# A first layer's residual added by TensorE and moved by ScalarE instead of added by VectorE

## The chip, the core and the metric

The kernel runs on one core of one Trainium2 chip. Five engines work side by side, each through its own queue of instructions in order: TensorE (PE, matmuls, with its weight loads as PEld), VectorE (DVE), ScalarE (ACT), GpSimd (POOL) and SyncE (SP, which here only issues transfers). They wait for one another through semaphores. The metric is the time of one execution on the device in microseconds (us), the median of several runs. The clock of TensorE has two levels, 1.2 and 2.4 GHz; the trace shows the granted share of the higher one.

## The reference

Two layers work on x, 8 images of 192 channels and 128 by 128 pixels in float32. Each adds to x a function of its group-normalised input (32 groups):

```python
x = x + _L0_conv_ref(_gn(x), L0_conv_w_qkv, L0_conv_w_dw, L0_conv_w_proj, L0_conv_temperature)
x = x + _L1_conv_ref(_gn(x), L1_conv_conv1_w, ...)
```

Only the first layer is touched. It makes q, k and v by a 1x1 convolution (192 to 576 channels) and a 3x3 depthwise convolution, normalises q and k, forms for each of 4 heads a 128 by 128 matrix of attention over image columns, applies its softmax to v, and projects the result by a 1x1 convolution `w_proj` (192 to 192). The residual of the title is the `x +` behind that projection; its sum, x1, is stored to HBM, and the mean and variance of its groups are taken for the second layer.

## The kernel before

The first layer is `layer0`. An image is cut into 16 chunks of 8 rows (1024 pixels). The attention of an image needs the whole image, so the work on two images runs together: a body (`body(head, tail, nxt, old)`) takes image `head` through its convolutions and Gram products chunk by chunk, and in the same chunk does attention and projection of image `tail`, the one before; it also takes the statistics of image `nxt`, and finishes the statistics of image `old`. There are 8 bodies, for images 0 to 7 as head (the first has no tail, the last no next image), and behind them a closing pass, `last`, which does the 16 chunks of attention and projection of image 7. Bodies 2 to 6 are one loop, the others are written out. "Image 5" below means the body in which image 5 is head.

Each engine's order in a chunk is written out by hand. TensorE (lines 456 to 501) goes: attention (L382) and Gram products of the first unit (L340), norms (L326), transposes (L348), the 1x1 products of the next chunk (L312, L318), then `project_a` for both halves of the chunk (L392: 128 of the 192 output channels, 2 times 512 pixels, in two accumulating matmuls each), then the Gram products of the second unit, its transposes and norms, a convolution of v by band matrices (L367), `project_b` (L403: the other 64 channels, the two halves side by side in one bank, four matmuls), and the rest. The Gram products wait for VectorE's taps. VectorE (lines 905 to 942) does the eight outer taps of the depthwise convolution (L781) in two units of 16 instructions, and between them the residual of the chunk before:

```python
dve.tensor_tensor(v, pP[(3 * i + j) % 2][:], v, ALU.add).then_inc(added, 1)
```

`v` is the slice of rA (128 channels) or rB (the other 64, two halves on 128 partitions) that a transfer has loaded with x, in two slots each, and `pP` are two banks of PSUM that take the three projection results in turn. The sum replaces x in place. `take_stats1` (L804, L806) takes the statistics of the sums, which releases the store. SyncE (lines 242 to 257) loads rA and rB for the next chunk (L218, L221), spreads v by 16 small transfers (L239), and stores the sums (L227, L230); a slot is loaded again only when its store has ended. ScalarE (lines 675 to 726) moves TensorE's results out of PSUM (L564, L620, L606, L611), scales the centre tap with which VectorE's taps begin (L574), and squares (L656) for the norms.

TensorE's norm sums at the end of an image (`sum_norms`, L424) use one of the two banks of the projection.

Of the kernel before, what the change touches and what calls it, by code (L numbers as in the profile page):

```python
# [41 lines left out]
NCH = H // R  # L42
# [34 lines left out]
def layer0(nc, ctx, B, x, x1, ident, groups, w_qkv, w_dw, w_proj, temp, qk_rows, row_band, gn1):  # L77
# [120 lines left out]
    with nc.Block() as block:  # L198
# [99 lines left out]
        def _(pe):  # L298
# [87 lines left out]
            def project_a(b, i, j, src=o):  # L386
                g = b * NCH + i
                pe.wait_ge(o_moved, g * 4 + 3 + j)

                at_least(pe, added, g * 3 + j - 1)  # L390
                for p in range(2):
                    mm = pe.matmul(pP[(3 * i + j) % 2][:], wp[:, p, 0:CA], src[:, p, j * 512:(j + 1) * 512],  # L392
                                   start=(p == 0), stop=(p == 1))
                mm.then_inc(proj_done, 1)

            def project_b(b, i, src=o):
                g = b * NCH + i
                pe.wait_ge(o_moved, g * 4 + 4)

                at_least(pe, added, g * 3 + 1)  # L400
                for p in range(2):
                    for j in range(2):
                        mm = pe.matmul(pP[(3 * i + 2) % 2][CB * j:CB * j + CB], wp[:, p, CA:C], src[:, p, j * 512:(j + 1) * 512],  # L403
                                       start=(p == 0), stop=(p == 1), skip_group_check=True)
                mm.then_inc(proj_done, 1)

            def group_sum(b, n, sv, at):

# [8 lines left out]

            def sum_norms(b):
                pe.wait_ge(n_taken, b + 1)
                for c in range(4):  # L420
                    for h in range(2):
                        for j in range(4):
                            m = 32 if c < 3 else 24
                            mm = pe.matmul(pP[0][32 * j:32 * j + m, 0:W], eye[:, 32 * c + 2 * j:32 * c + 2 * j + m], nsq[:, h, :],  # L424
                                           start=(c == 0 and h == 0), stop=(c == 3 and h == 1), skip_group_check=True)
                mm.then_inc(n_summed, 1)
# [99 lines left out]
        def _(act):  # L526
# [87 lines left out]
            def move_o(b, i, p, j, banks=(pO,), dst=(o,)):  # L614
                at = (b * NCH + i) * 4 + 2 * p + j

                if p == 0 and j == 0:
# [2 lines left out]
                act.activation(dst[i % len(dst)][:, p, j * 512:(j + 1) * 512], banks[(4 * i + 2 * p + j) % len(banks)][:],  # L620
                               ACT.Copy).then_inc(o_moved, 1)

            def move_sum(n, at):

                act.wait_ge(v_turned, at + 1)
                act.activation(gt[:, 2 + n, :], pV[:, 0:2], ACT.Copy).then_inc(v_moved, 1)
# [48 lines left out]
            def body(head, tail, nxt, old):  # L675
                for i in range(NCH):
# [22 lines left out]
                        move_o(tail, i, 1, 1)  # L699
                    if b2 is not None:  # L700
                        scale_centre(b2, i2, 0)
                    if i == NCH - 2 and nxt is not None:
                        move_sum(0, group_turn(head, 0, False))
                    square(head, i, 1, 0)
# [14 lines left out]
                    if b2 is not None:  # L719
                        move_y(b2, i2, 3)  # L720
                        scale_centre(b2, i2, 1)
                    if i == NCH - 1:
                        root_norms(head)
                    move_v(head, i, 1)
# [2 lines left out]

            def last(b, old):
                finish(None, b, old)
                for i in range(NCH):  # L730
                    for p in range(2):
                        for j in range(2):
                            move_o(b, i, p, j, last_banks, last_o)
                for n in range(2):
                    move_sum(n, group_turn(b, n, True))
                group_root(group_turn(b, 1, True), g1_a)
# [16 lines left out]
        def _(dve):  # L753
# [14 lines left out]
            def depthwise(b, i, u, between={}):  # L768
# [3 lines left out]
                for k, (dh, dw) in enumerate(TAPS):  # L772
# [3 lines left out]
                    for j, t in enumerate(UNITS[u]):  # L776
# [5 lines left out]
                                                 scalar=wdw[:, t, 3 * dh + dw:3 * dh + dw + 1], in1=out, op0=ALU.mult,  # L782
                                                 op1=ALU.add).then_inc(taps, 1)
                        n = n + 1

            def add_a(b, i):
                g = b * NCH + i
                dve.wait_ge(r_in[i % 2], 48 * (b * (NCH // 2) + i // 2 + 1))
                for j in range(2):
                    dve.wait_ge(proj_done, g * 3 + j + 1)  # L790
                    v = rA[:, i % 2, j * 512:(j + 1) * 512]
                    dve.tensor_tensor(v, pP[(3 * i + j) % 2][:], v, ALU.add).then_inc(added, 1)

            def add_b(b, i):
                g = b * NCH + i
                dve.wait_ge(proj_done, g * 3 + 3)
                v = rB[:, i % 2, :]
                dve.tensor_tensor(v, pP[(3 * i + 2) % 2][:], v, ALU.add).then_inc(added, 1)

            def take_stats1(b, i):  # L800
                g = b * NCH + i
# [103 lines left out]
            def body(head, tail, nxt, old):  # L905
                turns = [group_turn(head, n, False) for n in range(2)]
                for i in range(NCH):
                    first, second = {}, {}
                    if i and tail is not None:
                        first = {4: [(add_a, (tail, i - 1))]}  # L910
                    elif tail is not None:
                        first = {5: [(take_norms, (tail,))], 7: [(take_sums, (tail,))]}
                        second = {2: [(take_logits, (tail,))], 4: [(scale_weights, (tail,))]}
                        if old is not None:
                            first[4] = [(add_a, (old, NCH - 1))]
                            second[3] = [(gn1_part, (old, 1))]
                            second[6] = [(gn1_part, (old, 2))]
                    depthwise(head, i, 0, first)
                    if i == 0 and old is not None:
                        add_b(old, NCH - 1)  # L920
                        take_stats1(old, NCH - 1)
                        gn1_part(old, 0)
                    if i == 0 and tail is not None:
                        invert_norms(tail)
                    if nxt is not None:
                        for c in STATS[i][:-1]:
                            take_stats(nxt, c)
                    if i and tail is not None:
                        add_b(tail, i - 1)
                        take_stats1(tail, i - 1)  # L930
                    if nxt is not None and i == NCH - 2:
                        gn0_part(nxt, 0, turns)
                    if nxt is not None and i == NCH - 1:
                        gn0_part(nxt, 2, turns)
                    depthwise(head, i, 1, second)
                    if nxt is not None and i == NCH - 2:
                        gn0_part(nxt, 1, turns)
                    if nxt is not None:
                        for c in STATS[i][-1:]:
                            take_stats(nxt, c)  # L940

            def last(b, old):
                if old is not None:
                    add_a(old, NCH - 1)
                take_norms(b)
                take_sums(b)
                if old is not None:
                    add_b(old, NCH - 1)
                    take_stats1(old, NCH - 1)
                    gn1_part(old, 0)  # L950
                invert_norms(b)
# [4 lines left out]
                if old is not None:  # L956
                    gn1_part(old, 2)
                for i in range(NCH):
                    add_a(b, i)
                    add_b(b, i)  # L960
                    take_stats1(b, i)
                for part in range(3):
                    gn1_part(b, part)
# [988 lines left out]
```

## Time and profile before

| what | value |
|---|---|
| runs | 8678.82, 8671.41, 8652.48 us; median 8671.41 |
| profiled execution, and its span | 8653.73 us, 8652.2 us |
| mean granted clock of TensorE | 0.918 |
| TensorE busy | 7622.8 us, 88% |
| VectorE busy | 6949.3 us, 80% |
| ScalarE busy | 3743.2 us, 43% |
| first layer | from the start to about 6018 us |

The page of the profile has the busy time of each engine, then the span in 40 slices of some 216 us with the busy tenths of each; the first layer takes the first 28. Busy time of TensorE is modelled from pipelined records, so it can be busy without being full. The windows give the same for chosen stretches; timelines give rows in order of time, with the idle time before a row in brackets and what ended it; the list of waits sums these.

A float32 matmul leaves two records in the trace, so `x8` is four matmuls.

### The profile page before, as it was taken

How to read it: one execution, taken by the hardware profiler on the slowest of the kernel's cores; microseconds unless marked ns; L12 is line 12 of the kernel's file. 1: busy time of each engine (PE TensorE's matmuls, PEld its weight loads, DVE VectorE, ACT ScalarE, POOL GpSimd, SP SyncE). 2: the span in 40 equal slices, each digit the busy share in tenths (PEclk: the TensorE clock that was granted, in tenths of full speed). 3: DMA queues.
4: the chain of work that ended last, by engine and by line, in shares of the span. 5: the costliest groups of instructions: out<-in, count | busy, mean ns of one | idle time of the engine just before them, and what ended most of it. 6: DMA issues, size and time to landing. Idle time of an engine off the chain costs nothing. (4 is left out here: it accounts for less than half of the span.)

```text
span 8652.2 us, 134672 instructions
## 1 busy us (share of the span) xinstructions
PE 7622.8 (88%) x49332; PEld 4427.6 (51%) x49332; DVE 6949.3 (80%) x6438; ACT 3743.2 (43%) x5933; POOL 436.6 (5%) x774
## 2 busy tenths in 40 slices
PE   5888999999999999999999999998888839787676
PEld 3555555555555555555555555664332314476222
DVE  6998999999899899999989989993366557433444
ACT  2444444444444444444444444443777732232000
POOL 0000000000000000000000000000112210000000
PEclk9999999999999999999999999998766669898888
DMA  4112321322222232222222222215556535565999
GB/s 110 57 49 60 90 85 60 96 86 82 73 86 86 66 90 86 75 81 86 85 72 85 86 70 68 68 56 157 141 145 162 131 82 130 117 88 77 349 355 349
DMA packets 520298, 947.22 MB, mean 109 GB/s; under 512 B 120461, under 2 KB 312382, under 8 KB 499902
## 3 DMA queue, kind: packets, MB, share of 16 engines
q1 hardware_dynamic: 446526, 666.31, 28.2%
q0 software_dynamic: 52224, 172.28, 6.9%
q10 hardware_dynamic: 20992, 101.20, 2.9%
q8 instruction: 351, 5.75, 0.3%
q14 instruction: 205, 1.68, 0.1%
HBM read 586.86 MB, written 285.47 MB: 101 GB/s over the span
## 5 line engine op out<-in xcount | busy, mean ns | idle before, releaser
L781 DVE SCALAR_TENSOR_TENSOR dwo<-y,wdw,dwo 128x1016 f32<-128x1016 f32 (+1 forms) x4096 | 4903.9, 1273 | 94.3 <-ACT dwo L574 94.3
L312 PE MATMUL py<-xA,wqA 128*128 128x512 f32 (+1 forms) x2720 | 1286.0, 595 | 67.6 <-ACT yn L602 27.5
L367 PEld LDWEIGHTS pV<-band,yv 128*128 128x128 f32 x9216 | 1204.4, 191 | 184.3 <-issue 134.0
L367 PE MATMUL pV<-band,yv 128*128 128x192 f32 (+2 forms) x9216 | 1238.1, 293 | 29.1 <-ACT vT L606 27.0
L564 ACT ACTIVATE y<-py 128x512 f32<-128x512 f32 (+1 forms) x1088 | 565.6, 570 | 1037.2 <-PE py L318 1037.0
L318 PE MATMUL py<-xB,wqB 64*128 64x512 f32 (+2 forms) x2720 | 762.2, 622 | 0.0
L340 PE MATMUL pS<-dwo 64*128 64x128 f32 x8192 | 581.0, 297 | 167.3 <-DVE dwo L781 167.3
L312 PEld LDWEIGHTS py<-xA,wqA 128*128 128x128 f32 x2720 | 468.1, 194 | 502.2 <-issue 398.4
L656 ACT ACTIVATE sq<-dwo 128x1024 f32<-128x1024 f32 x512 | 540.0, 1055 | 360.3 <-DVE dwo L781 186.5
L340 PEld LDWEIGHTS pS<-dwo 64*128 64x128 f32 x8192 | 532.5, 205 | 293.7 <-DVE dwo L781 256.5
L1802 PE MATMUL pp<-ct,w2s 96*128 96x512 f32 x768 | 439.9, 734 | 225.1 <-DMA pxA<-x 224.3
L574 ACT ACTIVATE dwo<-y,wdw 128x1024 f32<-128x1024 f32 x512 | 559.0, 1145 | 0.0
L382 PEld LDWEIGHTS pO<-aT,vT 128*48 128x48 f32 x7520 | 395.0, 124 | 270.3 <-issue 259.7
L382 PE MATMUL pO<-aT,vT 128*48 128x128 f32 x7520 | 514.5, 280 | 11.5 <-ACT o L620 5.6
L611 ACT ACTIVATE vT<-pV 128x512 f32<-128x512 f32 x256 | 153.0, 598 | 836.5 <-PE pV L367 836.5
L318 PEld LDWEIGHTS py<-xB,wqB 64*128 64x128 f32 x2720 | 219.1, 188 | 481.9 <-issue 478.2
L392 PE MATMUL pP<-o,wp 128*128 128x512 f32 x960 | 446.2, 606 | 0.0
L1818 DVE TENSOR_TENSOR pxA<-pp,pxA 128x512 f32<-128x512 f32 x256 | 177.1, 692 | 328.8 <-PE pp L1802 328.8
L1802 PEld LDWEIGHTS pp<-ct,w2s 96*128 96x128 f32 x768 | 174.9, 235 | 489.5 <-issue 443.9
L348 PE MATMUL pV<-eye,dwo 128*128 128x128 f32 x2048 | 340.9, 290 | 2.9 <-ACT vT L606 2.9
L326 PE MATMUL pS<-sq,qkmask 128*32 128x256 f32 x4096 | 330.0, 394 | 7.7 <-ACT sq L656 7.7
L620 ACT ACTIVATE o<-pO 128x512 f32<-128x512 f32 x459 | 274.4, 598 | 142.9 <-PE pO L382 142.3
(210 smaller groups left out, 7825.1 us busy)
## 6 DMA issues: line engine op xcount, KB each, us to landing
rA<-x_in SPq DMA_DIRECT2D x138, 512.0 KB, 4.4
x<-rA SPq DMA_DIRECT2D x128, 512.0 KB, 2.9
fxA<-x SPq DMA_DIRECT2D x128, 512.0 KB, 4.1
pxA<-x SPq DMA_DIRECT2D x64, 1024.0 KB, 27.4
out<-pxA ACTq DMA_DIRECT2D x64, 1024.0 KB, 9.7
yv<-yn SPq DMA_DIRECT2D x2016, 32.0 KB, 1.9
xA<-x_in SPq DMA_DIRECT2D x112, 512.0 KB, 3.9
sA<-x_in POOLq DMA_DIRECT2D x112, 512.0 KB, 3.9
```

The lines of the kernel that those rows point to most:

```text
L312: pe.matmul(py[m][:, 0:k * W], wqA[:, t * 128:t * 128 + 128], xA[s][:, (r0 - first) * W:(r0 - first + k) * W], start=True, stop=False)
L318: pe.matmul(py[m][:, 0:k * W], wqB[half, t * 128:t * 128 + 128], xB[s][half, c:c + k * W], start=False, stop=True).then_inc(y_done, 1)
L340: pe.matmul(pS[a][:, u * W:(u + 1) * W], dwo[64 * a:64 * a + 64, tq, r, :], dwo[64 * a:64 * a + 64, tk, r, :], start=(first and r == 0), s ...
L348: mm = pe.transpose(pV[:, r * 128:(r + 1) * 128], dwo[:, UNITS[u][0], 4 * h + r, :], eye[:])
L367: mm = pe.matmul(pV[:, at:at + part.stop - part.start], block[:, dw:dw + W], band[:, n, dw, part], start=(c == 0 and dw == 0 and part.stop ...
L382: mm = pe.matmul(out[64 * a:64 * a + HC, r * W:(r + 1) * W], vT[:, R * i + 4 * j + r, 2 * p + a, :], aT[:, 2 * p + a, :], start=True, stop ...
L392: mm = pe.matmul(pP[(3 * i + j) % 2][:], wp[:, p, 0:CA], src[:, p, j * 512:(j + 1) * 512], start=(p == 0), stop=(p == 1))
L564: act.activation(y[:, t, r0:r0 + k, :], py[n % 2][:, 0:k * W], ACT.Copy).then_inc(y_moved, 1)
L574: act.activation(dwo[:, t], y[:, t, 1:R + 1, :], ACT.Copy, scale=wdw[:, t, 4:5]).then_inc(centre, 1)
L656: act.activation(sq[:], dwo[:, UNITS[u][k]].rearrange("p r w -> p (r w)"), ACT.Square).then_inc(sq_ready, 1)
L781: dve.scalar_tensor_tensor(out=out, in0=y[:, t, dh:dh + R, lo + dw - 1:hi + dw - 1], scalar=wdw[:, t, 3 * dh + dw:3 * dh + dw + 1], in1=ou ...
L1802: pe.matmul(ps[(PIECES * i + k) % BANKS][:], w[:, m, :], ct[:, s, j * 512:(j + 1) * 512], start=True, stop=True).then_inc(done, 1)
```

## The change

The three residual adds of a chunk leave VectorE. TensorE's projection groups stay open and are ended by one more matmul each, whose weights are the identity `eye` and whose moving operand is the loaded x in rA or rB; so the bank then holds the sum. ScalarE moves the sum from the bank over x (`add_a`, `add_b`), and `added` is counted there. TensorE, instead of VectorE, waits for the load (`r_in`), ahead of the first identity matmul of a chunk. VectorE keeps the statistics, which wait for `added` as before. `sum_norms` waits for the move that frees its bank. In the closing pass ScalarE's loop runs one chunk longer, since it now follows the projection.

```diff
+                    pe.matmul(pP[(3 * i + j) % 2][:], wp[:, p, 0:CA], src[:, p, j * 512:(j + 1) * 512],
+                              start=(p == 0), stop=False)
+                if j == 0:
+                    pe.wait_ge(r_in[i % 2], 48 * (b * (NCH // 2) + i // 2 + 1))
+                pe.matmul(pP[(3 * i + j) % 2][:], eye[:], rA[:, i % 2, j * 512:(j + 1) * 512], start=False,
+                          stop=True).then_inc(proj_done, 1)
...
+                pe.matmul(pP[(3 * i + 2) % 2][:], eye[:], rB[:, i % 2, :], start=False, stop=True,
+                          skip_group_check=True).then_inc(proj_done, 1)
...
             def sum_norms(b):
                 pe.wait_ge(n_taken, b + 1)
+                at_least(pe, added, (b - 1) * NCH * 3 + 3 * NCH - 1)
...
+            def add_a(b, i, j):
+                act.wait_ge(proj_done, (b * NCH + i) * 3 + j + 1)
+                act.activation(rA[:, i % 2, j * 512:(j + 1) * 512], pP[(3 * i + j) % 2][:], ACT.Copy).then_inc(added, 1)
+
+            def add_b(b, i):
+                act.wait_ge(proj_done, (b * NCH + i) * 3 + 3)
+                act.activation(rB[:, i % 2, :], pP[(3 * i + 2) % 2][:], ACT.Copy).then_inc(added, 1)
...
                     if b2 is not None:
                         scale_centre(b2, i2, 0)
+                    if tail is not None:
+                        add_a(tail, i, 0)
+                        add_a(tail, i, 1)
                     if i == NCH - 2 and nxt is not None:
                         move_sum(0, group_turn(head, 0, False))
                     square(head, i, 1, 0)
...
                         scale_centre(b2, i2, 1)
+                    if tail is not None:
+                        add_b(tail, i)
...
-                for i in range(NCH):
+                for i in range(NCH + 1):
                     for p in range(2):
                         for j in range(2):
-                            move_o(b, i, p, j, last_banks, last_o)
+                            if i < NCH:
+                                move_o(b, i, p, j, last_banks, last_o)
+                        if i:
+                            add_a(b, i - 1, p)
+                    if i:
+                        add_b(b, i - 1)
...
-                dve.wait_ge(r_in[i % 2], 48 * (b * (NCH // 2) + i // 2 + 1))
-                for j in range(2):
-                    dve.wait_ge(proj_done, g * 3 + j + 1)
-                    v = rA[:, i % 2, j * 512:(j + 1) * 512]
-                    dve.tensor_tensor(v, pP[(3 * i + j) % 2][:], v, ALU.add).then_inc(added, 1)
...
-                        first = {4: [(add_a, (tail, i - 1))]}
...
-                        add_b(tail, i - 1)
                         take_stats1(tail, i - 1)
...
                 for i in range(NCH):
-                    add_a(b, i)
-                    add_b(b, i)
                     take_stats1(b, i)
```

On TensorE, in a chunk of a middle body, between the last attention products of the chunk (L382) and the Gram products of the second unit (L340), before:

```order
L382 MATMUL pO<-aT,vT 48x128 x7
L392 MATMUL pP1<-o,wp 128x512 [waits added,o_moved]
L392 MATMUL pP1<-o,wp 128x512
L392 MATMUL pP0<-o,wp 128x512 [waits added,o_moved]
L392 MATMUL pP0<-o,wp 128x512
L340 MATMUL pS0<-dwo 128x128 [waits taps]
```

and now:

```order
L382 MATMUL pO<-aT,vT 48x128 x7
L392 MATMUL pP1<-o,wp 128x512 [waits added,o_moved]
L392 MATMUL pP1<-o,wp 128x512
L396 MATMUL pP1<-rA,eye 128x512 [waits r_in1]
L392 MATMUL pP0<-o,wp 128x512 [waits added,o_moved]
L392 MATMUL pP0<-o,wp 128x512
L396 MATMUL pP0<-rA,eye 128x512
L340 MATMUL pS0<-dwo 128x128 [waits taps]
```

Each bank gets a third matmul, on rA, and the first of them brings the wait for the load. The same happens once more behind L403, now L406, with rB.

On ScalarE, in a chunk of a body, around the scaled centre of the next chunk's first unit (L574, now L579) and the squares of the second (L656, now L669), before:

```order
L620 ACTIVATE o<-pO 128x512 [waits av_done]
L574 ACTIVATE dwo<-y,wdw 128x1024 [waits y_moved,v_turned,sq_used]
L574 ACTIVATE dwo<-y,wdw 128x1024 [waits y_moved]
L656 ACTIVATE sq<-dwo 128x1024 [waits sq_used,taps]
L606 ACTIVATE vT<-pV 128x4x2x16 [waits v_turned]
L656 ACTIVATE sq<-dwo 128x1024 [waits sq_used]
```

and now:

```order
L625 ACTIVATE o<-pO 128x512 [waits av_done]
L579 ACTIVATE dwo<-y,wdw 128x1024 [waits y_moved,v_turned,sq_used]
L579 ACTIVATE dwo<-y,wdw 128x1024 [waits y_moved]
L630 ACTIVATE rA<-pP1 128x512 [waits proj_done]
L630 ACTIVATE rA<-pP0 128x512 [waits proj_done]
L669 ACTIVATE sq<-dwo 128x1024 [waits sq_used,taps]
L611 ACTIVATE vT<-pV 128x4x2x16 [waits v_turned]
L669 ACTIVATE sq<-dwo 128x1024 [waits sq_used]
```

The two moves of rA stand behind the scaled centre and ahead of the square, and wait for TensorE's projection of the same chunk; the move of rB stands further down.

## Rows read from the trace of the kernel before

**Rows 1.** The page, parts 1 and 2: busy us, share, count; tenths by slice.

```profile
PE 7622.8 (88%) x49332; PEld 4427.6 (51%) x49332; DVE 6949.3 (80%) x6438; ACT 3743.2 (43%) x5933; POOL 436.6 (5%) x774
...
PE   5888999999999999999999999998888839787676
...
DVE  6998999999899899999989989993366557433444
...
PEclk9999999999999999999999999998766669898888
```

**Rows 2.** Windows: stretch, length, busy (count) by engine, clock, DMA share, GB per second.

```profile
3932.24:4323.03 390.79, 379.85 (x2738) 228.44 (x2737) 390.79 (x370) 189.06 (x307) 14.62 (x27) 1.00 0.28 86
5215.27:5766.99 551.72, 547.38 (x3954) 329.93 (x3953) 542.51 (x495) 270.62 (x443) 0.00 (x0) 1.00 0.23 69
5862.00:6005.00 143.00, 143.00 (x1213) 81.33 (x1210) 58.19 (x91) 36.51 (x62) 0.00 (x0) 1.00 0.47 155
```

**Rows 3.** Timeline of TensorE, image 4: start, length, work, count, idle before.

```profile
3523.44 2.06 PE L340 MATMUL pS<-dwo 64*128 64x128 f32 x32 [1.04 <-DVE dwo L781]
...
3562.13 3.70 PE L392 MATMUL pP<-o,wp 128*128 128x512 f32 x8
3566.86 2.06 PE L340 MATMUL pS<-dwo 64*128 64x128 f32 x32 [1.03 <-DVE dwo L781]
```

**Rows 4.** Timeline of TensorE, then of VectorE, image 7, two chunks.

```profile
5440.55 3.70 PE L392 MATMUL pP<-o,wp 128*128 128x512 f32 x8
5444.18 2.06 PE L340 MATMUL pS<-dwo 64*128 64x128 f32 x32
...
5446.75 0.64 PE L326 MATMUL pS<-sq,qkmask 128*32 128x256 f32 x8
...
5486.62 2.06 PE L340 MATMUL pS<-dwo 64*128 64x128 f32 x32
...
5443.38 9.61 DVE L781 SCALAR_TENSOR_TENSOR dwo<-y,wdw,dwo 128x1016 f32<-128x1016 f32 x8 [0.71 <-ACT dwo L574]
```

**Rows 5.** Timeline of VectorE, image 4: the adds and what follows them.

```profile
3578.01 1.30 DVE L792 TENSOR_TENSOR rA<-pP,rA 128x512 f32<-128x512 f32 x2
3579.21 9.62 DVE L781 SCALAR_TENSOR_TENSOR dwo<-y,wdw,dwo 128x1016 f32<-128x1016 f32 x8
3588.72 0.70 DVE L798 TENSOR_TENSOR rB<-pP,rB 128x512 f32<-128x512 f32 x1
3589.32 1.30 DVE L804 BATCH_NORM_STATS2 bn<-rA 128x6 f32<-128x512 f32 x2
```

**Rows 6.** Timeline of TensorE, closing pass, one chunk.

```profile
5882.64 1.98 PE L392 MATMUL pP<-o,wp 128*128 128x512 f32 x4
...
5886.44 1.99 PE L392 MATMUL pP<-o,wp 128*128 128x512 f32 x4
5888.36 1.94 PE L403 MATMUL pP<-o,wp 128*64 128x512 f32 x8
5890.12 1.92 PE L382 MATMUL py<-aT,vT 128*48 128x128 f32 x32
```

**Rows 7.** Waits of TensorE, 800 to 5862 us: total, times, longest; one timeline row.

```profile
PE pS L340 <- DVE dwo L781: 92.9, 79, 3.8
...
3611.60 3.54 PE L340 MATMUL pS<-dwo 64*128 64x128 f32 x32 [2.11 <-DVE dwo L781]
```

**Rows 8.** The page, part 5, ScalarE: work, count, busy us, mean ns, idle before.

```profile
L656 ACT ACTIVATE sq<-dwo 128x1024 f32<-128x1024 f32 x512 | 540.0, 1055 | 360.3 <-DVE dwo L781 186.5
...
L620 ACT ACTIVATE o<-pO 128x512 f32<-128x512 f32 x459 | 274.4, 598 | 142.9 <-PE pO L382 142.3
```

**Rows 9.** Timeline of SyncE, two issues; the page, part 6: us to landing last.

```profile
3217.46 0.35 SPq L218 DMA_DIRECT2D rA<-x_in  x1
...
5877.81 0.33 SPq L218 DMA_DIRECT2D rA<-x_in  x1
...
rA<-x_in SPq DMA_DIRECT2D x138, 512.0 KB, 4.4
```

More of the change, by code:

```diff
@@ L391, in project_a @@
                 for p in range(2):
-                    mm = pe.matmul(pP[(3 * i + j) % 2][:], wp[:, p, 0:CA], src[:, p, j * 512:(j + 1) * 512],
-                                   start=(p == 0), stop=(p == 1))
-                mm.then_inc(proj_done, 1)
+                    pe.matmul(pP[(3 * i + j) % 2][:], wp[:, p, 0:CA], src[:, p, j * 512:(j + 1) * 512],
[4 more added lines that the diff above has]
+                          stop=True).then_inc(proj_done, 1)
             def project_b(b, i, src=o):
@@ L402, in project_b @@
                     for j in range(2):
-                        mm = pe.matmul(pP[(3 * i + 2) % 2][CB * j:CB * j + CB], wp[:, p, CA:C], src[:, p, j * 512:(j + 1) * 512],
-                                       start=(p == 0), stop=(p == 1), skip_group_check=True)
-                mm.then_inc(proj_done, 1)
+                        pe.matmul(pP[(3 * i + 2) % 2][CB * j:CB * j + CB], wp[:, p, CA:C], src[:, p, j * 512:(j + 1) * 512],
+                                  start=(p == 0), stop=False, skip_group_check=True)
+                pe.matmul(pP[(3 * i + 2) % 2][:], eye[:], rB[:, i % 2, :], start=False, stop=True,
+                          skip_group_check=True).then_inc(proj_done, 1)
             def group_sum(b, n, sv, at):
@@ L784, in depthwise @@
                         n = n + 1
-            def add_a(b, i):
-                g = b * NCH + i
-                dve.wait_ge(r_in[i % 2], 48 * (b * (NCH // 2) + i // 2 + 1))
-                for j in range(2):
-                    dve.wait_ge(proj_done, g * 3 + j + 1)
-                    v = rA[:, i % 2, j * 512:(j + 1) * 512]
-                    dve.tensor_tensor(v, pP[(3 * i + j) % 2][:], v, ALU.add).then_inc(added, 1)
[L794 to L798, printed above, removed]
             def take_stats1(b, i):
@@ L908, in body @@
                     first, second = {}, {}
-                    if i and tail is not None:
-                        first = {4: [(add_a, (tail, i - 1))]}
-                    elif tail is not None:
+                    if i == 0 and tail is not None:
                         first = {5: [(take_norms, (tail,))], 7: [(take_sums, (tail,))]}
@@ L914, in body @@
                         if old is not None:
-                            first[4] = [(add_a, (old, NCH - 1))]
                             second[3] = [(gn1_part, (old, 1))]
@@ L919, in body @@
                     if i == 0 and old is not None:
-                        add_b(old, NCH - 1)
                         take_stats1(old, NCH - 1)
@@ L942, in last @@
             def last(b, old):
-                if old is not None:
-                    add_a(old, NCH - 1)
                 take_norms(b)
@@ L947, in last @@
                 if old is not None:
-                    add_b(old, NCH - 1)
                     take_stats1(old, NCH - 1)
```

## The prediction

> **What bounds the kernel now.** I read the page first: TensorE is busy 7622.8 us (88%) and VectorE 6949.3 us (80%), and both stand at 8 or 9 tenths through the first 28 slices, the first layer [rows 1]. Two engines that both look full cannot be told apart there, so I cut the layer into stretches with the windows [rows 2]. In nine chunks of image 5 (390.79 us, 43.42 us each) VectorE is busy 390.79 us: it never stops. TensorE is busy 379.85 us. In thirteen chunks of image 7, where no next image's statistics are taken, the chunk falls to 551.72 / 13 = 42.44 us, and now VectorE has 9.2 us free and TensorE 4.3 us. In the closing pass TensorE is busy without a gap, 143.00 of 143.00 us, and VectorE for 58.19.
>
> The timelines tell who waits for whom. In a middle image TensorE waits once in each chunk, 1.03 us before the Gram products of the second unit, for VectorE's taps; the distance of two such rows is 3566.86 - 3523.44 = 43.42 us [rows 3]. In image 7 that wait is gone: the projection runs straight into the Gram products, the period is 5486.62 - 5444.18 = 42.44 us, and it is VectorE that waits 0.71 us, for ScalarE's scaled centre, which follows TensorE's products [rows 4]. So TensorE's own chain takes 42.44 us a chunk and VectorE's 43.42 us: VectorE sets the pace of the middle images, but TensorE stands only 0.98 us behind it. That small number decides this case.
>
> **What it takes from VectorE.** Three adds per chunk. Two of them last from 3578.01 to the next start at 3579.21, 0.60 us each, and the third from 3588.72 to 3589.32, 0.60 us [rows 5]. That is 1.80 us of 43.42, so VectorE's own chunk becomes 41.62 us. Statistics and taps stay.
>
> **What it gives to TensorE.** Three matmuls of 512 columns with the identity. No row shows this one, but the projection beside it has the same form, 128 by 128 weights and 512 float32 columns. Four of those take 5444.18 - 5440.55 = 3.63 us up to the next work [rows 4]; a group of two takes 5888.36 - 5886.44 = 1.92 us [rows 6]. The difference, 1.71 us, is two more matmuls within a running group: 0.855 us each. Bounds for the price: 1.92 / 2 = 0.96 us where each carries its share of a group's start, and nothing where TensorE had room inside its busy time. I take 0.855, because the first two identity matmuls stand inside a running group and the third is followed by work of its own full shape. Three make 2.57 us a chunk, and TensorE's chunk becomes 42.44 + 2.57 = 45.01 us, against 41.62 for VectorE. The bound changes hands.
>
> **What goes with VectorE's lateness.** From 800 to 5862 us, images 1 to 7, TensorE waited 92.9 us for the taps in 79 places [rows 7]. After 13 of these places (chunks 2 and 14 of images 1 to 6, chunk 15 of image 7) the Gram products also ran slow, at the lower clock: 3.54 us after a wait of 2.11 us [rows 7], against 2.06 us in the ordinary chunk [rows 4]; 13 times 1.48 makes 19.2 us. With TensorE later by 2.57 us and VectorE shorter by 1.80 us I take all 112.1 us as returned. What is late next is TensorE itself.
>
> **What costs nothing, and its cover.** ScalarE gets three moves of 0.60 us [rows 8], 1.8 us a chunk; it is busy 189.06 of 390.79 us [rows 2], so there is room in sum. Their place in its queue matters more. The two first moves stand ahead of the squares that TensorE's norm products need. Those products start 5446.75 - 5444.18 = 2.57 us after the projection's end [rows 4]; the second move and the square behind it take 0.60 + 1.06 = 1.66 us [rows 8], which leaves 0.9 us of cover. If that cover went wholly, the price would be at most the two moves, 1.2 us a chunk. The third move falls under the convolution that follows it on TensorE.
>
> TensorE's new wait, for the loaded input, has all the rest of TensorE queued behind it. The load for the next chunk is issued at 3217.46 and takes 4.4 us [rows 9]; the projection that uses it comes most of a 43 us chunk later. In the closing pass it is closest: issued at 5877.81 [rows 9], landed by 5882.2 or, with its two small parts, about 5884; the projection starts at 5882.64 and would come to the identity 1.92 us later, at 5884.56 [rows 6]. The longer chunk and the earlier statistics (one behind the last move, where an add and three stood) widen that. I count nothing. VectorE's statistics now wait for ScalarE's move; behind them stand the taps of the second unit, but VectorE has 45.01 - 41.62 = 3.4 us free in each chunk. SyncE's queue keeps its order.
>
> **The sum.** Images 1 to 7 have 7 x 16 = 112 chunks with a projection: 112 x 2.57 = +287 us. In the closing pass TensorE has no gap, so everything adds: two matmuls at 0.855 and the third, which follows half-width products and is followed by half-width ones, as a group of its own with the 0.2 us that a group of two shows beyond 2 x 0.855 [rows 6]: 2.77 us, 16 times, +44 us. Returned: -112 us. Together +219 us. The profiled execution took 8653.7 us: 8873 us. The median of the runs, 8671.4, lies 17.7 us above it and would give 8891. The four timings of one kernel scatter over 26 us, so I forecast 8880 us, between the two.
>
> A rule of the Trainium skill speaks for another result. Its page "Perfetto Trace Analysis", section "Identifying the Most-Contended Engine", says that occupancy is a fair measure for VectorE but that matmul busy time is not one for TensorE, and that the engine with the highest occupancy should be relieved first; the section "Optimizing Scalar/DVE Operations" adds that work of a full VectorE may go to ScalarE. By that, the full VectorE sets the time, and the first rival below is the result; the trace agrees on VectorE in image 5 and not on the room of TensorE, which image 7 denies.
>
> **The rivals.** *TensorE has room, and the kernel gets faster.* The records of matmuls overlap, so a busy TensorE need not be a full one. Then the identity hides in the stream, the waits at the second Gram in images 1 to 6 and at the end of image 7 go, and the time is 8654 - 112 = 8541 us. It decides where an identity matmul costs less than 112 / 384 = 0.29 us. For it: VectorE without any gap [rows 2]. Against it: in image 7 VectorE had slack, and the chunk still stood at 42.44 us with TensorE's gaps at 4.3 us of 551.72; and 0.29 is a third of what a matmul of this shape adds.
>
> *No change.* The same room, but only in part: an identity at about 0.3 us, 8654 us. No row of 512 columns is near it.
>
> *ScalarE's queue stalls TensorE as well.* The moves in front of the squares, should the 0.9 us not hold: 112 x 1.2 = 134 us more, about 9010 us, and anything between. Against it: the cover, and that the squares need nothing of the third move.
>
> *The load is late.* TensorE asks for it earlier than VectorE did. In the closing pass, 16 waits of up to 2 us: 30 us more, 8910 us. Against it: the margin grows with the chunk.
>
> **How the numbers follow.** Forecast as worked out 0.80, ScalarE's stall 0.09, the late load 0.03, faster 0.05, no change 0.03. The first three are slower: 0.92. A difference under 0.3% (26 us) counts as no change. The range: below, the sum of 8873 less 38 us, which is 0.1 us for each of the 384 matmuls whose price no row shows directly: 8835. Above, from 8891, the upper price of 0.96 (384 x 0.105 = 40 us) and a part of a stall, 8950. It leaves out the two rivals of room and the full stall.
>
> **What would show it.** Right: rows of the identity in TensorE's timeline, two for each matmul as the projection has them (8 for four [rows 4]), 0.43 us apart; a chunk of about 45.0 us in all images from 1 on, the same in the middle images as in image 7; no wait of the Gram products for taps; gaps on VectorE of some 3 us a chunk before its taps, put down to ScalarE's scaled centre; a closing pass some 44 us longer without a gap on TensorE. Wrong: a chunk of 43 us or less, norm products that wait for the squares, or identity rows that wait for a transfer.

## The result and the profile after

The changed kernel takes 8861.61 us (median of 4 runs, 8843.42 to 8867.25) against 8672.78 us for the kernel before on the same chip. The ratio is 1.0218, with a 95% interval of 1.0196 to 1.0241: slower by 189 us. The forecast was 8880 us, with a range of 8835 to 8950 us. The profiled execution took 8864.0 us, its span is 8862.2 us.

The page of the changed kernel, parts 1 and 2, answers [rows 1]:

```profile
PE 7911.1 (89%) x50100; PEld 4547.1 (51%) x50100; DVE 6735.6 (76%) x6054; ACT 3948.1 (45%) x6317; POOL 435.0 (5%) x774
...
PE   5888999999999999999999999999888838788666
...
DVE  7998998999899899899989988881255666433343
...
PEclk9999999999999999999999999999766769898788
```

TensorE has 768 more instructions (two records for each of 384 identity matmuls) and 288 us more of busy time; VectorE has 214 us less, ScalarE 205 us more. The shares alone (TensorE 88 to 89%) hardly move, although the kernel is 2% longer. As before, the windows say more. This is image 5 (nine chunks), image 7 (thirteen chunks) and a piece of the closing pass, with the columns of [rows 2]:

```profile
4023.78:4427.82 404.04, 402.40 (x2792) 238.81 (x2790) 376.44 (x344) 203.06 (x334) 14.56 (x27) 1.00 0.29 83
5345.37:5930.63 585.26, 580.92 (x4033) 345.02 (x4031) 520.48 (x456) 292.39 (x482) 0.00 (x0) 1.00 0.22 65
6060.00:6200.00 140.00, 140.00 (x988) 72.15 (x985) 23.36 (x36) 47.76 (x80) 0.00 (x0) 1.00 0.39 128
```

In image 5 the chunk is now 404.04 / 9 = 44.89 us, where [rows 2] had 43.42 us; in image 7 it is 585.26 / 13 = 45.02 us, where it was 42.44. The two stretches used to differ by VectorE's lateness, and now they are the same within 0.13 us. In image 5 it was VectorE that had no gap. Now TensorE is busy for 402.40 of 404.04 us and VectorE has 27.6 us free. The bound has changed hands.

The timeline of TensorE in image 5 shows the new rows (L396 and L408, two records for each matmul) and the chunk around them (start, length, work, count, idle before):

```profile
4104.10 1.13 PE L408 MATMUL pP<-rB,eye 128*128 128x512 f32 x2
4105.06 4.74 PE L367 MATMUL pV<-band,yv 128*128 128x192 f32 x36
4113.57 2.06 PE L340 MATMUL pS<-dwo 64*128 64x128 f32 x32
...
4126.65 1.98 PE L392 MATMUL pP<-o,wp 128*128 128x512 f32 x4
4128.47 1.02 PE L396 MATMUL pP<-rA,eye 128*128 128x512 f32 x2
4129.33 1.88 PE L392 MATMUL pP<-o,wp 128*128 128x512 f32 x4
4131.05 1.02 PE L396 MATMUL pP<-rA,eye 128*128 128x512 f32 x2
4132.00 2.06 PE L340 MATMUL pS<-dwo 64*128 64x128 f32 x32
4134.57 0.64 PE L326 MATMUL pS<-sq,qkmask 128*32 128x256 f32 x8
4138.70 0.64 PE L326 MATMUL pS<-sq,qkmask 128*32 128x256 f32 x8
4139.52 4.84 PE L367 MATMUL pV<-band,yv 128*128 128x192 f32 x36 [0.18 <-ACT vT L611]
...
4158.46 2.06 PE L340 MATMUL pS<-dwo 64*128 64x128 f32 x32
```

Read the starts, since the lengths overlap. The first identity holds the engine from 4128.47 to 4129.33, 0.86 us. The Gram products at 4132.00 have no wait in brackets any more, where [rows 3] had 1.03 us for the taps. The norm products follow 2.57 us after the Gram products, as in [rows 4], and have no wait for the squares. The only gap of the chunk is 0.18 us ahead of the convolution, and it was there before. From one first Gram row to the next, 4158.46 - 4113.57 = 44.89 us.

The same chunk on VectorE:

```profile
4112.56 13.16 DVE L804 SCALAR_TENSOR_TENSOR dwo<-y,wdw,dwo 128x1016 f32<-128x1016 f32 x11
4125.64 1.28 DVE L788 BATCH_NORM_STATS2 bn<-sA 128x6 f32<-128x512 f32 x2
4126.83 0.68 DVE L789 BATCH_NORM_STATS2 bn<-sB 128x6 f32<-128x512 f32 x1
4129.47 19.12 DVE L804 SCALAR_TENSOR_TENSOR dwo<-y,wdw,dwo 128x1016 f32<-128x1016 f32 x16 [1.96 <-ACT dwo L579]
4148.51 1.28 DVE L813 BATCH_NORM_STATS2 bn<-rA 128x6 f32<-128x512 f32 x2
4150.90 0.69 DVE L815 BATCH_NORM_STATS2 bn<-rB 128x6 f32<-128x512 f32 x1 [1.11 <-ACT rB L634]
```

VectorE now waits twice in a chunk: 1.96 us for ScalarE's scaled centre, and 1.11 us for ScalarE's third move. Both are slack of an engine that is early. The sums over 800 to 6225 us (total, times, longest) say the same of the whole stretch; the second line is the closing pass alone:

```profile
DVE dwo L804 <- ACT dwo L579: 256.4, 105, 5.9
DVE bn L813 <- ACT rA L630: 137.5, 16, 12.4
DVE bn L815 <- ACT rB L634: 126.8, 103, 1.6
```

And this is a chunk of the closing pass on TensorE, to be read beside [rows 6]:

```profile
6063.66 1.98 PE L392 MATMUL pP<-dwo,wp 128*128 128x512 f32 x4
6065.48 1.02 PE L396 MATMUL pP<-rA,eye 128*128 128x512 f32 x2
6066.44 1.08 PE L382 MATMUL pO<-aT,vT 128*48 128x128 f32 x16
...
6071.09 1.94 PE L406 MATMUL pP<-dwo,wp 128*64 128x512 f32 x8
6072.96 1.13 PE L408 MATMUL pP<-rB,eye 128*128 128x512 f32 x2
6074.02 1.08 PE L382 MATMUL py<-aT,vT 128*48 128x128 f32 x16
```

### The profile page after: what moved, and what is told of

Its sections match the earlier page's. It is cut to its first block and busy times, and to the rows that moved or that the text cites. A ratio compares the mean times of both kernels' runs of the same rounds, so it can differ in the third digit from the quotient of the medians.

```text
span 8862.2 us, 136322 instructions
## 1 busy us (share of the span) xinstructions
PE 7911.1 (89%) x50100; PEld 4547.1 (51%) x50100; DVE 6735.6 (76%) x6054; ACT 3948.1 (45%) x6317; POOL 435.0 (5%) x774
## 5 line engine op out<-in xcount | busy, mean ns | idle before, releaser
L312 PE MATMUL py<-xA,wqA 128*128 128x512 f32 (+1 forms) x2720 | 1282.5, 594 | 70.4 <-ACT yn L607 27.6
L669 ACT ACTIVATE sq<-dwo 128x1024 f32<-128x1024 f32 x512 | 539.6, 1054 | 197.9 <-PE pS L326 171.7
L340 PE MATMUL pS<-dwo 64*128 64x128 f32 x8192 | 559.6, 289 | 74.1 <-DVE dwo L804 74.1
L340 PEld LDWEIGHTS pS<-dwo 64*128 64x128 f32 x8192 | 512.0, 199 | 195.0 <-DVE dwo L804 167.5
L579 ACT ACTIVATE dwo<-y,wdw 128x1024 f32<-128x1024 f32 x512 | 558.3, 1143 | 0.0
L382 PEld LDWEIGHTS pO<-aT,vT 128*48 128x48 f32 x7520 | 394.5, 124 | 271.0 <-issue 260.4
L382 PE MATMUL pO<-aT,vT 128*48 128x128 f32 x7520 | 514.8, 280 | 11.5 <-ACT o L625 5.6
L392 PE MATMUL pP<-o,wp 128*128 128x512 f32 x960 | 464.5, 606 | 0.0
L348 PEld LDWEIGHTS pV<-eye,dwo 128*128 128x128 f32 x2048 | 217.5, 142 | 227.6 <-issue 206.6
```

Of the source, the lines that this page charges most:

```text
L312: pe.matmul(py[m][:, 0:k * W], wqA[:, t * 128:t * 128 + 128], xA[s][:, (r0 - first) * W:(r0 - first + k) * W], start=True, stop=False)
L340: pe.matmul(pS[a][:, u * W:(u + 1) * W], dwo[64 * a:64 * a + 64, tq, r, :], dwo[64 * a:64 * a + 64, tk, r, :], start=(first and r == 0), s ...
L348: mm = pe.transpose(pV[:, r * 128:(r + 1) * 128], dwo[:, UNITS[u][0], 4 * h + r, :], eye[:])
L382: mm = pe.matmul(out[64 * a:64 * a + HC, r * W:(r + 1) * W], vT[:, R * i + 4 * j + r, 2 * p + a, :], aT[:, 2 * p + a, :], start=True, stop ...
L579: act.activation(dwo[:, t], y[:, t, 1:R + 1, :], ACT.Copy, scale=wdw[:, t, 4:5]).then_inc(centre, 1)
L669: act.activation(sq[:], dwo[:, UNITS[u][k]].rearrange("p r w -> p (r w)"), ACT.Square).then_inc(sq_ready, 1)
```

## The experiments

Two theories stand against each other. The first: TensorE's chain sets the pace as soon as the identities are in it, so they are the whole loss, and VectorE's relief is worth only the waits that go. The other: the loss comes from ScalarE's moves and the handing over between three engines. The first two kernels complete a square: with and without identities on TensorE, with VectorE's adds or with ScalarE's moves.

### Without the identities

```diff
                 for p in range(2):
-                    pe.matmul(..., start=(p == 0), stop=False)
-                pe.matmul(pP[(3 * i + j) % 2][:], eye[:], rA[...], start=False, stop=True).then_inc(proj_done, 1)
+                    mm = pe.matmul(..., start=(p == 0), stop=(p == 1))
+                mm.then_inc(proj_done, 1)
```

(The same in `project_b`; the wait for the load stays, ahead of the projection.)

> The changed kernel without the three identity matmuls; ScalarE still moves the three banks and VectorE still only takes statistics (the residual is left out of the result). Theory 1, TensorE's chain sets the pace and the identities are the whole loss: the chunk falls from 45.0 to 42.3-42.45 us, no wait for the taps comes back, since VectorE stands at 41.6 us, and the closing pass gives back 2.9 us a chunk: 8862 - 112 x 2.58 - 16 x 2.9 = about 8527 us, and not above 8560 (the kernel before less the 112 us of its waits). Rival A, the loss is ScalarE's three moves in its queue and the handing over between engines: the chunk stays near 45 us and the time near 8862 us. Shared cause: in between, with waits of TensorE's norm products on the squares.

Measured: 8519.61 us, ratio to the kernel before 0.9835 (0.9805 to 0.9864). The windows of eight chunks of image 5 and thirteen of image 7:

```profile
3844.49:4183.05 338.56, 337.09 (x2434) 203.05 (x2432) 334.49 (x306) 179.79 (x297) 12.97 (x24) 1.00 0.30 88
5091.98:5643.69 551.71, 547.37 (x3954) 329.94 (x3952) 519.14 (x456) 291.09 (x482) 0.00 (x0) 1.00 0.24 69
```

The chunk is 338.56 / 8 = 42.32 us in image 5 and 551.71 / 13 = 42.44 us in image 7. ScalarE does all its moves here (291.09 us busy in image 7, 292.39 in the changed kernel), and the time is 342 us lower than that of the changed kernel. The moves cost nothing; the identities are the loss.

### The identities beside VectorE's adds

```diff
 # the kernel before, with project_a and project_b of the changed kernel:
+                pe.matmul(pP[(3 * i + j) % 2][:], eye[:], rA[...], start=False, stop=True).then_inc(proj_done, 1)
 # and VectorE as it was:
                     dve.tensor_tensor(v, pP[(3 * i + j) % 2][:], v, ALU.add).then_inc(added, 1)
```

> The kernel before, its three VectorE adds and its ScalarE as they are, with the three identity matmuls of the changed kernel added to TensorE (the residual is counted twice). Theory 1: VectorE at 43.4 us a chunk is hidden behind TensorE at 45.0 us, so the time is that of the changed kernel, 8862 us (8845 to 8885), and TensorE waits for no taps: the relief of VectorE is worth nothing once the identities are there. Rival B, VectorE's relief still gives back the 112 us of waits beside the identities: without it 8862 + 112 = 8974 us. Rival A, ScalarE's moves are part of the loss: without them clearly under 8862 us.

Measured: 8894.22 us (8848.51 to 8914.56), ratio 1.0259 (1.0220 to 1.0298). That is above the expected 8845 to 8885 us, so the stretches have to be looked at. First image 5 (nine chunks) and image 7 (thirteen), then the second layer of this kernel, and then the second layer of the changed kernel:

```profile
4021.00:4425.00 404.00, 402.36 (x2792) 238.64 (x2792) 392.42 (x371) 187.93 (x307) 14.60 (x27) 1.00 0.28 83
5340.03:5925.28 585.25, 580.92 (x4032) 344.84 (x4030) 543.63 (x495) 270.62 (x443) 0.00 (x0) 1.00 0.22 65
...
6218.70:8889.70 2671.00, 2048.24 (x9092) 1001.20 (x9092) 1280.86 (x831) 966.02 (x1285) 255.48 (x433) 0.77 0.65 175
```

```profile
6223.20:8862.20 2639.00, 1999.04 (x9092) 992.96 (x9092) 1281.01 (x831) 961.25 (x1285) 253.28 (x433) 0.79 0.65 177
```

In the first layer the two kernels are the same: 404.00 and 404.04 us for nine chunks, 585.25 and 585.26 us for thirteen, and the layer ends at 6218.7 and 6223.2 us. VectorE carries its adds (392.42 us busy for 376.44) inside the time it has free. The 32 us lie in the second layer, which no edit here touches, and there the granted clock is 0.77 for 0.79. So the expectation holds for the layer that was changed: once TensorE is bound, taking 1.8 us a chunk from VectorE is worth nothing.

The square, by image. A stretch runs from the first Gram products of an image to those of the next; the last one ends with the last TensorE instruction of the first layer:

```
us                        before    changed   no identity   identity and adds
image 1                    727.7      751.6         710.8               751.6
image 4                    730.7      750.9         709.8               751.1
image 6                    727.7      749.4         706.9               747.8
image 7, closing pass      839.6      919.7         836.4               919.7
end of the first layer    6015.9     6223.2        5889.7              6218.7
```

From the end row come the two terms of the change: the identities cost 6223.2 - 5889.7 = +333.5 us, and VectorE's relief without them gives 5889.7 - 6015.9 = -126.2 us. Their sum is the +207.3 us between the first two columns. A few microseconds of both are not the change's: image 0's first Gram products, ahead of which no chunk is projected, start at 121.9, 120.0, 118.1 and 117.3 us in the four kernels. Counted from there, the identities cost 331.5 us and VectorE's relief gives 122.4, together +209.1 us.

### Half an identity

```diff
-                pe.matmul(pP[...][:], eye[:], rA[:, i % 2, j * 512:(j + 1) * 512], start=False, stop=True)
+                pe.matmul(pP[...][:, 0:256], eye[:], rA[:, i % 2, j * 512:j * 512 + 256], start=False, stop=True)
```

(The same in `project_b`. The projection's own matmul carries the stop mark again, as in the kernel before.)

> The changed kernel with each identity matmul over the first 256 of its 512 columns (the residual of the other half is left out). Theory 1 with the price in the columns streamed: each identity costs 0.43 us instead of 0.86 us, the chunk is 43.7 us, the closing chunk 10.8 us, and the time 8862 - 112 x 1.28 - 16 x 1.4 = about 8696 us (8685 to 8715); VectorE at 41.6 us stays hidden. Rival C, the price is one of starting a matmul or of its weights: unchanged, near 8862 us. Rival A: unchanged too, and the chunk stays at 45.0 us.

Measured: 8705.67 us, ratio 1.0039 (1.0019 to 1.0059). Image 5, eleven chunks, and image 7, thirteen:

```profile
3802.07:4281.82 479.75, 477.75 (x3413) 291.74 (x3411) 461.48 (x420) 247.19 (x408) 17.83 (x33) 1.00 0.30 85
5216.21:5784.82 568.61, 564.27 (x4032) 344.83 (x4030) 520.48 (x456) 291.07 (x482) 0.00 (x0) 1.00 0.23 67
```

The chunk is 43.61 us in image 5 and 43.74 us in image 7. Without identities it was 42.32 and 42.44, with whole ones 44.89 and 45.02: half the columns, half the price (1.28 to 1.30 us a chunk), with as many matmuls. The price here is in the columns, not in starting a matmul.

### One of the three adds, and only where VectorE is late

```diff
+                if residual:            # images 1 to 6
+                    pe.wait_ge(r_in[i % 2], ...)
+                    mm = pe.matmul(pP[(3 * i + 2) % 2][:], eye[:], rB[:, i % 2, :], start=False, stop=True, ...)
 ...
-                        add_b(tail, i - 1)
+                        if nxt is None:
+                            add_b(tail, i - 1)
```

(ScalarE moves that bank in the place where the changed kernel does; the adds into rA stay on VectorE, and rB gets a semaphore of its own.)

> The kernel before with one of the three adds of a chunk moved, the half-width one (rB), to TensorE's identity and ScalarE's move, and only in images 1 to 6, where VectorE is late; image 7 and the closing pass as before. Theory 1, the pace is the later of the two chains: TensorE 42.3 + 0.9 to 1.0 = 43.2 to 43.3 us, VectorE 43.42 - 0.60 = 42.8 us, so the chunk goes from 43.42 to 43.2-43.3 us, the wait of 1.03 us for the taps shrinks to under 0.3 us, and most of the 12 slow Gram groups go: 96 x 0.15 + 12 x 1.48 = about 30 us, 8640 us (8625 to 8660). Rival D, the two engines are coupled by their handing over and every identity adds to the chunk in full: 8673 + 96 x 0.86 = 8755 us. Rival E, nothing changes: 8673 us.

Measured: 8625.67 us, ratio 0.9956 (0.9938 to 0.9973): faster by 39 us. In the traces, counted from image 0's first Gram products, the first layer is 31 us shorter. Eight chunks of image 5:

```profile
3902.27:4247.79 345.52, 344.05 (x2453) 206.09 (x2449) 344.74 (x323) 171.20 (x281) 12.97 (x24) 1.00 0.30 86
```

TensorE's waits for the taps from 800 to 5788 us (total, times, longest):

```profile
PE pS L341 <- DVE dwo L792: 5.4, 6, 3.8
```

The chunk is 345.52 / 8 = 43.19 us, and both engines are full: TensorE with its 42.32 plus one identity of 0.86, VectorE with 344.74 of 345.52 us. Of the 92.9 us of waits in [rows 7] 5.4 are left. The same edit that loses 189 us as three adds in every image gains 39 us as one add in six images, because the pace is that of the later chain, and TensorE stood only a microsecond behind.

### Two more moves on ScalarE

```diff
                 v = rA[:, i % 2, j * 512:(j + 1) * 512]
+                for n in range(2 * j):
+                    act.activation(v, pP[(3 * i + j) % 2][:], ACT.Copy).then_inc(once, 1)
+                    act.wait_ge(once, (b * NCH + i) * 2 + n + 1)
                 act.activation(v, pP[(3 * i + j) % 2][:], ACT.Copy).then_inc(added, 1)
```

> The changed kernel in which ScalarE carries out the second of its three moves three times over (each copy waiting for the one before it), ahead of the squares for TensorE's norm products. It measures the cover that the prediction put at 0.9 us: in the trace of the changed kernel the square ends at 4704.99 us and the norm products start at 4705.91 us. Two more copies are 1.2 to 1.5 us a chunk. Theory 1 with that cover: TensorE's norm products now wait for the squares 0.3 to 0.6 us, the chunk goes from 44.9-45.0 to 45.2-45.6 us, and the time to 8862 + 112 x 0.3 to 0.6 = 8895 to 8930 us. Rival F, there is no cover and ScalarE's queue already set the pace: 112 x 1.35 = 150 us more, about 9010 us. Rival G, ScalarE's place has no bearing at all: 8862 us.

Measured: 8920.69 us, ratio 1.0306 (1.0270 to 1.0342). TensorE and ScalarE in image 5:

```profile
4025.65 2.06 PE L341 MATMUL pS<-dwo 64*128 64x128 f32 x32
4028.61 0.64 PE L327 MATMUL pS<-sq,qkmask 128*32 128x256 f32 x8 [0.32 <-ACT sq L674]
...
4027.01 0.60 ACT L635 ACTIVATE rA<-pP 128x512 f32<-128x512 f32 x1
4027.50 1.05 ACT L674 ACTIVATE sq<-dwo 128x1024 f32<-128x1024 f32 x1
```

And ScalarE's square in the changed kernel, whose Gram products start at 4132.00 in the timeline above:

```profile
4132.60 1.05 ACT L669 ACTIVATE sq<-dwo 128x1024 f32<-128x1024 f32 x1
```

The square now starts 4027.50 - 4025.65 = 1.85 us after the Gram products. In the changed kernel that is 0.60 us, so the two copies delay it by 1.25 us. The norm products come 2.96 us after the Gram products instead of 2.57, that is 0.39 us later, and now they wait for the square. The cover is 1.25 - 0.39 = 0.86 us; the prediction had 0.9. The chunk is 45.28 us for 44.89. So ScalarE's queue would have been a stall a little further on, and the two moves of the change stay just inside its cover.

### The residual added by the transfer itself

If VectorE is late by a microsecond and TensorE has no room, the add must go to a third place.

```diff
 # TensorE without identities; ScalarE moves into rA, rB; SyncE loads no input there; GpSimd:
+                pool.wait_ge(added, g * 3 + 2)
+                pool.dma_start(rA[:, s, :], img(x, b)[...], accum_op=ALU.add).then_inc(r_in[s], 16)
 # ScalarE, ahead of a chunk's first move:
+                at_least(act, x1_out[i % 2], 48 * (b * (NCH // 2) + i // 2))
 # VectorE takes the chunk's statistics inside the second unit's taps:
+                        second = {2: [(take_stats1, (tail, i - 1))]}
```

(GpSimd issues the loads for the next image's statistics in between.)

> The residual is added by neither TensorE nor VectorE: ScalarE moves the projection into rA and rB as in the changed kernel, and a transfer issued by GpSimd adds the input onto it there (in place of the load of the input that SyncE issued); VectorE takes the chunk's statistics later, in the second unit's taps. Theory 1: TensorE stays at 42.3-42.44 us a chunk, VectorE at 41.6 us, the waits for the taps and the slow Gram groups go, and the closing pass gets only the last transfer behind it, 5 to 10 us: about 8667 - 112 + 8 = 8563 us (8530 to 8590), chunk 42.3-42.44 us. Rival H, the adding transfers are so slow that the statistics, the stores and the loads queued behind them on SyncE come late: chunk above 43.4 us, over 8670 us. Rival I, VectorE was not the reason of the waits: chunk 43.4 us, 8667 us.

Measured: 8582.75 us, ratio 0.9901 (0.9870 to 0.9931). Nine chunks of image 5:

```profile
3798.24:4179.12 380.88, 379.23 (x2739) 228.43 (x2737) 375.93 (x344) 202.28 (x334) 38.39 (x54) 1.00 0.36 88
```

What VectorE and TensorE waited for from image 7's last chunk to the end of the layer (total, times, longest):

```profile
DVE bn L821 <- DMA rB<-x_in: 149.7, 17, 17.7
...
PE pP L413 <- ACT rA L638: 15.2, 7, 2.9
PE pV L423 <- DVE st L837: 11.5, 1, 11.5
```

The chunk is 380.88 / 9 = 42.32 us, TensorE's own chain, and TensorE waits for no taps there. The closing pass is worse: VectorE waits 149.7 us for the adding transfers, and TensorE 15.2 us for ScalarE's moves, which now wait for the stores, and once, at the end, 11.5 us for VectorE's last statistics, behind the last adding transfer. From image 7 on, the layer takes 866.4 us, where it took 836.4 without identities.

### The same, with VectorE's adds in the closing pass

```diff
             def last(b, old):
                 ...
+                    add_a(b, i)
+                    add_b(b, i)
                     take_stats1(b, i, True)
```

(SyncE loads the input ahead for this pass, as in the kernel before.)

> The kernel with the adding transfers in the images' chunks, but in the closing pass the adds go back to VectorE with the input loaded ahead of it by SyncE, as in the kernel before. The kernel with adding transfers throughout kept TensorE at 42.32-42.44 us a chunk and lost about 30 us in image 7 and the closing pass (866.4 us from image 7 on to the end of the first layer, against 836.4 us without identities and without any added residual). Theory 1: in the closing pass VectorE has room (58 of 143 us busy in the kernel before), so its adds cost nothing there and the 30 us come back: the stretch from image 7 on falls to 836-842 us and the time to 8583 - 28 = about 8555 us (8530 to 8575). Rival J: the 30 us are not the wait for the last transfers but TensorE's waits for ScalarE's moves, which lie at the start of the pass: then 8570 to 8583 us.

Measured: 8539.85 us (8525.74 to 8549.36), ratio 0.9850 (0.9822 to 0.9878). From image 7's first Gram products to the end of the layer:

```profile
5050.73:5891.10 840.37, 816.06 (x6200) 497.68 (x6198) 685.32 (x674) 387.95 (x650) 40.98 (x48) 0.99 0.32 82
```

The stretch is back at 840.4 us. This version beats both kernels: it is 137 us under the kernel before (8677.28 us on the same chip), and by the medians 322 us under the changed one. Of the 26 us that come back, TensorE's waits name most: the 15.2 us for ScalarE's moves are gone, and the wait for VectorE's last statistics falls from 11.5 to 4.3 us. Both went back to the adding transfers, since a store follows the statistics, and the statistics waited for the transfer.

The rule of the Trainium skill that the prediction weighed (page "Perfetto Trace Analysis", sections "Identifying the Most-Contended Engine" and "Optimizing Scalar/DVE Operations") is borne out for VectorE: relieving the fullest engine pays in this kernel, as long as the work goes where there is room. The change sent the work to TensorE, and there the trace shows none. That this run stands at 8540 us, where the prediction put its first rival at 8541 us, is luck. That figure was for identities which cost TensorE nothing, and this kernel has none; and it was the profiled 8654 us less 112, while this run lies 137 us under a median of 8677.

The Trainium skill has on its page "DMA: Bandwidth & Descriptors", section "SWDGE vs HWDGE vs iDMA", that accumulating transfers are issued by GpSimd only. The kernels here issue theirs from GpSimd and try no other engine. In the trace GpSimd's busy time in nine chunks rises from 14.56 to 38.39 us, and up to image 7's last chunk VectorE's statistics waited for the transfers 45.8 us in 56 places, in time that VectorE had free (375.93 of 380.88 us busy).

## Why the prediction came out as it did

**The price of an identity: right.** 0.855 us was taken from the projection's own rows, 2.57 us a chunk. Measured: 44.89 - 42.32 = 2.57 us in image 5, 45.02 - 42.44 = 2.58 us in image 7. The two records of an identity are 0.43 us apart on rA, as foretold, and 0.53 us on rB. Half the columns cost half of it, which is why a neighbour of the same form was the row to take.

**The closing pass: right in kind, a little short.** The prediction had 2.77 us a chunk. The two identities of `project_a` come to 1.71 us together, as worked out: a group and its identity take 6066.44 - 6063.66 = 2.78 us where the group took 1.92 us [rows 6], 0.86 us more each. The third is 6074.02 - 6071.09 = 2.93 us for the half-width products and the identity, against 5890.12 - 5888.36 = 1.76 us [rows 6], so 1.17 us and not the 1.06 us that the group of two had suggested. From the last Gram products to the end of the layer the pass takes 232.8 us instead of 188.2: +44.6 us, where the prediction had +44, as the last chunk grows by less than the others.

**What goes with VectorE's lateness: the mis-sized term.** The prediction returned 112 us, by adding up the idle time of 79 waits and 13 slow Gram groups. Without identities the first layer ends 126.2 us earlier. Of these, 3.8 us lie ahead of image 0's first Gram products (121.87 us before, 118.07 without identities), where no chunk is projected yet and the profiled kernels scatter from 111.7 to 121.9 us. So the term measures 122.4 us, 10 more than the prediction had. Part of the difference can be read in the rows of before. The idle column says 1.03 us ahead of the Gram products. The starts say more: from the projection to the Gram products it is 3566.86 - 3562.13 = 4.73 us in image 4 [rows 3], and 5444.18 - 5440.55 = 3.63 us in image 7 [rows 4], so 1.10 us. The projection's last matmul overlaps what follows when nothing waits, and that overlap of 0.07 us is lost too. Over 79 waits it would be 5.5 us. Two places gave back less than was put down for them. In the kernel without identities image 7's last chunk still waits 2.0 us for the taps, and its Gram group takes 2.92 us. In image 1's chunk before the last the Gram group is down to 2.06 us, but the convolution behind it takes 6.46 us at a granted clock of 0.74, where it otherwise takes 4.84. The rest is spread over the chunks and the turns between the images, and no run here separates it.

The prediction also took TensorE's chain from image 7, 42.44 us, for all images; in images 2 to 6 it is 42.32 us, as the wait ahead of the convolution is 0.18 us there and 0.33 us in image 7. That does not enter the sum, but the chunk of these images came out at 44.89 us and not at 45.01.

**The sum.** +219 us was predicted. The layer got 207.3 us longer: +333.5 for the identities (predicted +331) and -126.2 (predicted -112), of which the start takes 1.9 and 3.8 us. The second layer took 2.7 us more, and the spans differ by 210 us. The medians differ by 189 us, because the profiled execution of the kernel before lies 19 us under its median and that of the changed kernel 2 us above. The second layer scatters by as much: its TensorE work takes from 2622.6 to 2664.0 us in the profiled executions above, with the same code in all. The forecast lies 18 us above the measured median; some 10 us of that are the term that was too small, and the rest is within the scatter.

**VectorE's gaps: right in size, wrong in place.** The prediction had gaps of some 3 us a chunk ahead of the taps. There are 1.96 + 1.11 = 3.07 us, but the second part stands ahead of the statistics, where VectorE waits for ScalarE's third move: the new wait of the change, in slack, as the kernel with both showed.

**ScalarE's queue and the load: right.** No norm products wait for the squares in the chunks, and the measured cover of 0.86 us says how near it was. TensorE waits for no transfer into rA, although the loads land in 6.7 us now instead of 4.4 [rows 9].

**The rivals.** That TensorE had room falls with the first experiment: an identity costs 0.86 us in every chunk, three times the 0.29 us from which that rival decided. What spoke against it was one place, image 7, where VectorE had slack and TensorE still did not go faster than 42.44 us.

## What to carry to other kernels

When two engines both look full, find a stretch where one of them has slack: its period there is the other's own chain, and the difference between the two chains is all that can be won by moving work, here 1.1 us in an ordinary chunk. Price the moved work on its new engine against that difference before moving it: 0.86 us fitted once and gained 39 us, 2.57 us did not and lost 189. If neither engine has room, look for a third carrier; here a transfer that adds as it lands brought the chunk down to TensorE's own 42.32 us.

## What was not expected of the hardware

A transfer that adds onto SBUF takes 2 us longer here than a plain load beside it, and still costs nothing in the images' chunks. In the kernel with adding transfers throughout, the page's part on DMA issues has an adding transfer and a plain load of the same size, both issued by GpSimd (count, KB each, median us to landing):

```profile
rA<-x_in POOLq DMA_DIRECT2D x128, 512.0 KB, 6.1
...
sA<-x_in POOLq DMA_DIRECT2D x112, 512.0 KB, 4.1
```

Plain loads vary by as much from kernel to kernel: those of rA, issued by SyncE, took 4.4 us in the kernel before [rows 9] and 6.7 us in the changed one. The second layer's scatter was a second surprise: with the same instructions its length went from 2639.00 to 2671.00 us as the granted clock of the stretch went from 0.79 to 0.77, which is more than the smaller effects measured here. It is why they are read from the first layer's rows and not from the medians.
